# Moving output, transposes, weighted sums and the last denominators within the blocks of a fused attention kernel

## The diff under test

Within a block of 32 tiles, the batches of weighted sums are now 2 steps after tile 16, 3 after tile 24 and 3 after tile 5 of the next block (before: 3 after 13, 3 after 24, 2 after 2). The output moves from tile 13 to 11, the transposes back from 24 to 16, the copy of the sums from 3 to 10, and the row of maxima from 28 to 29. The slots run ten ahead of the tiles where they ran eight. In the last block the outputs and transposes of the two blocks before are placed at tiles 11, 16, 20 and 28. VectorE takes over the last two quads of block 14 and its joining, and adds up quads 0 to 4 of block 15, where it added pairs; the rest of the last denominator is summed by TensorE with a matrix of ones, and VectorE copies it.

```diff
...
@@ -140,6 +140,7 @@
+        self.ones = sb("ones", [P, CI])
...
@@ -791,7 +796,8 @@
         quad_in = {k: sem(f"quad_in{k}") for k in (2, 5, 6, 7)}
         folded = [sem(f"folded{b}") for b in range(2)]
         joined = sem("joined")
-        pair_added = sem("pair_added")
+        end_step = sem("end_step")
+        z_mm = sem("z_mm")
         z_ready = sem("z_ready")
         y_ready = sem("y_ready")
         out_mm = sem("out_mm")
@@ -804,26 +810,29 @@
 
 
         STEPS = MT // 4
-        STEPS_AFTER = {13: (0, 1, 2), 24: (3, 4, 5), MT + 2: (6, 7)}
-        AFTER_COPY = 3
-        AFTER_OUT, AFTER_BACK = 13, 24
-        LAST_OUT = 29
+        STEPS_AFTER = {16: (0, 1), 24: (2, 3, 4), MT + 5: (5, 6, 7)}
+        AFTER_COPY = 10
+        AFTER_OUT, AFTER_BACK = 11, 16
+        END_OUT, END_BACK = {11: BLOCKS - 3, 20: BLOCKS - 2}, {16: BLOCKS - 3, 28: BLOCKS - 2}
+        END_ADDED = 5
         SLOTS = 4 * CHUNKS
         SCALE_AFTER_SLOT = 9
         LOW_AFTER_SLOT = (3, 15)
-        LEAD = 8
+        LEAD = 10
         FIRST_LEAD, ROW_AT = 4, 3
-        TWO_AFTER = (3, 9, 15, 21)
-        AFTER_NMAX, AFTER_ROW, AFTER_ROW_COPY = SLOTS - 1 - LEAD, 28, 29
+        TWO_AFTER = (3, 6, 9, 12, 15, 18)
+        AFTER_NMAX, AFTER_ROW, AFTER_ROW_COPY = SLOTS - 1 - LEAD, 29, 29
 
         def out_after(g, t):
 
-            if g >= 2 and t == AFTER_OUT:
-                return [g - 2]
-            return [g - 1] if g == BLOCKS - 1 and t == LAST_OUT else []
+            if g == BLOCKS - 1:
+                return [END_OUT[t]] if t in END_OUT else []
+            return [g - 2] if g >= 2 and t == AFTER_OUT else []
 
         def back_after(g, t):
 
+            if g == BLOCKS - 1:
+                return [END_BACK[t]] if t in END_BACK else []
             return [g - 2] if g >= 2 and t == AFTER_BACK else []
 
         def slots_after(g, t):
@@ -849,7 +858,7 @@
                 turns += [("slot", n) for n in slots_after(g, t)]
                 turns += [("out", f) for f in out_after(g, t)] + [("back", f) for f in back_after(g, t)]
                 turns += [("row", g + 1)] if g + 1 < BLOCKS and t == AFTER_ROW else []
-        turns += [("back", BLOCKS - 2), ("out", BLOCKS - 1), ("back", BLOCKS - 1)]
+        turns += [("z", BLOCKS - 1), ("out", BLOCKS - 1), ("back", BLOCKS - 1)]
         turn_of = {turn: i for i, turn in enumerate(turns)}
 
         def ring_bank(kind, n):
@@ -876,7 +885,9 @@
         def wait_quad_summed(engine, g, k):
 
             if g == BLOCKS - 1:
-                engine.wait_ge(pair_added, 2 * k + 1)
+                engine.wait_ge(end_step, 6)
+            elif g == BLOCKS - 2 and k >= 6:
+                engine.wait_ge(end_step, k - 5)
             elif k in quad_in:
                 engine.wait_ge(quad_in[k], 16 * (g + 1))
             else:
@@ -939,14 +950,11 @@
                     fold(g - 1, 0)
                 add_two(g, 1)
                 add_quad(g, 5)
-                add_quad(g, 6)
+                if g < BLOCKS - 2:
+                    add_quad(g, 6)
                 if g >= 1:
                     fold(g - 1, 1)
                     join(g - 1)
-            add_quad(BLOCKS - 2, 7)
-            fold(BLOCKS - 2, 0)
-            fold(BLOCKS - 2, 1)
-            join(BLOCKS - 2)
 
         @block.tensor
         def _(pe):
@@ -1010,6 +1018,16 @@
                                           gt[:, t, g // CHUNKS * CI:(g // CHUNKS + 1) * CI],
                                           prob[:, prob_slot(g, t), :], start=(s == 0), stop=(s == STEPS - 1))
                 mm.then_inc(pv_done, 1)
+
+            def last_denominator(n, total, j):
+
+                g = BLOCKS - 1
+                if n == 0:
+                    free_bank("z", g)
+                for i in range(4):
+                    mm = nc.tensor.matmul(ps[CI * i:CI * i + CI, ring_bank("z", g), :], ones[:], total[:, i, :],
+                                          start=(n == 0), stop=(n == j))
+                mm.then_inc(z_mm, 1)
 
             def project_out(f):
 
@@ -1088,11 +1106,17 @@
                             weighted_sum(g - 1, s)
                     for s in STEPS_AFTER.get(t, ()):
                         weighted_sum(g, s)
-            for t in sorted(STEPS_AFTER):
-                if t >= MT:
-                    for s in STEPS_AFTER[t]:
-                        weighted_sum(BLOCKS - 1, s)
-            transpose_back(BLOCKS - 2)
+            g = BLOCKS - 1
+            pe.wait_ge(end_step, 5 + END_ADDED - 1)
+            last_denominator(0, quad_sum(g, 0), 3)
+            last_denominator(1, quad(g, 5), 3)
+            pe.wait_ge(exp_done, MT * g + 28)
+            last_denominator(2, quad(g, 6), 3)
+            for s in STEPS_AFTER[max(STEPS_AFTER)][:-1]:
+                weighted_sum(g, s)
+            pe.wait_ge(exp_done, MT * (g + 1))
+            last_denominator(3, quad(g, 7), 3)
+            weighted_sum(g, STEPS - 1)
             project_out(BLOCKS - 1)
             transpose_back(BLOCKS - 1)
 
@@ -1148,26 +1172,54 @@
                     dve.wait_ge(row_mm, m)
                 nc.vector.tensor_reduce(nmax[:, KR:KR + 3 * (KR + ROWS + 1) + 1:KR + ROWS + 1], tmax[:, m % 2], AX_X, ALU.max, negate=True).then_inc(nmax_ready, 1)
 
-            def add_pair(k):
+            def add_late_quad(k):
+
+                g = BLOCKS - 2
+                if k == 6:
+                    dve.wait_ge(quad_in[2], 16 * (g + 1))
+                else:
+                    dve.wait_ge(end_step, 1)
+                dve.wait_ge(exp_done, MT * g + 4 * (k + 1))
+                total = quad_sum(g, 0)[:]
+                nc.vector.tensor_tensor(total, total, quad(g, k), ALU.add).then_inc(end_step, 1)
+
+            def join_late():
+
+                g = BLOCKS - 2
+                first, second = quad_sum(g, 0), quad_sum(g, 1)
+                dve.wait_ge(end_step, 2)
+                nc.vector.tensor_tensor(first[:, 0:2, :], first[:, 0:2, :], first[:, 2:4, :],
+                                        ALU.add).then_inc(end_step, 1)
+                dve.wait_ge(quad_in[5], 16 * (g + 1))
+                nc.vector.tensor_tensor(second[:, 0:2, :], second[:, 0:2, :], second[:, 2:4, :],
+                                        ALU.add).then_inc(end_step, 1)
+                dve.wait_ge(end_step, 4)
+                nc.vector.tensor_tensor(first[:, 0:2, :], first[:, 0:2, :], second[:, 0:2, :],
+                                        ALU.add).then_inc(end_step, 1)
+                dve.wait_ge(end_step, 5)
+                dve.wait_ge(z_ready, g)
+                dve.wait_ge(out_mm, g)
+                nc.vector.tensor_tensor(zsum[:], first[:, 0, :], first[:, 1, :], ALU.add).then_inc(z_ready, 1)
+
+            def add_last_quad(k):
 
                 g = BLOCKS - 1
-                total = quad_sum(g, 0)[:, 0:2, :]
                 if k == 1:
                     dve.wait_ge(z_ready, g - 1)
                 else:
-                    dve.wait_ge(pair_added, k - 1)
-                dve.wait_ge(exp_done, MT * g + 2 * k + 2)
-                pair = prob[:, prob_slot(g, 2 * k):prob_slot(g, 2 * k) + 2, :]
-                first = prob[:, prob_slot(g, 0):prob_slot(g, 0) + 2, :]
-                nc.vector.tensor_tensor(total, first if k == 1 else total, pair, ALU.add).then_inc(pair_added, 1)
-
-            def add_last():
+                    dve.wait_ge(end_step, 4 + k)
+                dve.wait_ge(exp_done, MT * g + 4 * (k + 1))
+                total = quad_sum(g, 0)[:]
+                nc.vector.tensor_tensor(total, quad(g, 0) if k == 1 else total, quad(g, k),
+                                        ALU.add).then_inc(end_step, 1)
+
+            def copy_last_denominator():
 
                 g = BLOCKS - 1
-                dve.wait_ge(pair_added, MT // 2 - 1)
+                dve.wait_ge(z_mm, 4)
                 dve.wait_ge(out_mm, g)
-                total = quad_sum(g, 0)
-                nc.vector.tensor_tensor(zsum[:], total[:, 0, :], total[:, 1, :], ALU.add).then_inc(z_ready, 1)
+                nc.vector.tensor_scalar(zsum[:], ps[:, ring_bank("z", g), :], 1.0, None,
+                                        ALU.mult).then_inc(z_ready, 1)
 
             def normalize(f):
 
@@ -1194,13 +1246,13 @@
                     both.scale_last(dve)
                 if n in LOW_AFTER_SLOT:
                     low_part(nc, dve, both, 6 + LOW_AFTER_SLOT.index(n))
-            dve.wait_ge(consts1_set, 3)
+            dve.wait_ge(consts1_set, 5)
             negated_maxima(0)
             for n in range(SLOTS, SLOTS + FIRST_LEAD):
                 reduce_slot(n)
-            dve.wait_ge(consts1_set, 3)
-
-            for g in range(BLOCKS):
+            dve.wait_ge(consts1_set, 5)
+
+            for g in range(BLOCKS - 1):
                 for t in range(MT):
                     for n in slots_after(g, t):
                         reduce_slot(n)
@@ -1208,12 +1260,20 @@
                         normalize(f)
                     for f in back_after(g, t):
```

(30 more changed lines are left out.)

## The program it belongs to

```python
# layer 0: local attention over a 3x3 window, result x
# layer 1, non-local attention, b=16, c=64, h=w=64, Ci=32:
g_x = _proj(x, Wg, bg).transpose(0, 2, 1)
theta_x = _proj(x, Wt, bt).transpose(0, 2, 1)
phi_x = _proj(x, Wp, bp)
f = jnp.einsum('bnd,bdm->bnm', theta_x, phi_x)
f_div_C = jax.nn.softmax(f, axis=-1)
y = jnp.einsum('bnm,bmd->bnd', f_div_C, g_x)
y = y.transpose(0, 2, 1).reshape(b, Wg.shape[0], h, w)
W_y = jnp.einsum('od,bdhw->bohw', Ww, y) + bw[None, :, None, None]
return W_y + x
```

## Where the time went without the edit

| what | value |
|---|---|
| time, median of 3 | 643.08 us |
| profiled execution, its time | 643.83 us |
| its span on the slowest core | 642.0 us |
| spans of the 8 cores | 628.9 to 642.0 us |
| busy PE / DVE / ACT / POOL | 613.8 / 485.0 / 328.0 / 426.5 us |
| granted clock of TensorE, 220 to 615 us / 615 to 642 us | 1.00 / 0.81 |
| chain of waits, 420 to 479 us: output L1022 and L1023, 16 matmuls | 1.85 us |
| the same: transposes back L1031, four | 0.66 us |
| the same: row of maxima L994, four | 0.44 us |

### Its profile

The page is one execution under the profiler, slowest core; times in us unless marked ns, Lnnn a source line. Parts: engine busy times, 40 slices in busy tenths (PEclk is TensorE's granted clock), DMA queues, the critical chain, the costliest instruction groups (busy, mean ns, idle before and its releaser), DMA issues.

```text
span 642.0 us, 10365 instructions; the slowest of 8 cores (628.9 to 642.0 us)
## 1 busy us (share of the span) xinstructions
PE 613.8 (96%) x4012; PEld 349.4 (54%) x4012; DVE 485.0 (76%) x752; ACT 328.0 (51%) x616; POOL 426.5 (66%) x243
## 2 busy tenths in 40 slices
PE   9989999798999999999999999999999999999893
PEld 3345455466766555555655556555555565555442
DVE  2487786998798878778777787778778787788395
ACT  2140312313115777566765676657666575666750
POOL 3026686889522468697777867787778776877750
PEclk9998888887876999999999999999999999999996
DMA  8520000002455697697876979769697696977901
GB/s 184 113 64 15 1 2 2 2 2 58 103 120 115 138 186 160 140 188 148 173 160 127 194 142 189 148 130 199 137 192 146 134 196 132 189 148 149 188 17 26
DMA packets 15441, 77.94 MB, mean 121 GB/s; under 512 B 2528, under 2 KB 2528, under 8 KB 7520
## 3 DMA queue, kind: packets, MB, share of 16 engines
q0 software_dynamic: 8640, 62.92, 48.8%
q1 hardware_dynamic: 6464, 14.08, 10.0%
q10 hardware_dynamic: 288, 0.27, 0.2%
HBM read 5.96 MB, written 2.10 MB: 13 GB/s over the span
## 4 chain that ended last, share of the span: by engine, by line
PE 71%; DVE 20%; ACT 4%; issue 3%; POOL 2%; DVEq 0%; POOLq 0%
PE ps L1009 17%; PE ps L1076 15%; PE ps L985 12%; DVE tmax L1142 11%; PE ps L597 6%; DVE quads_late L1162 4%; PE ps L614 3%; PE ps L645 3%; PE ps L1022 2%; PE ps L1023 2%; PE ps L646 2%; DVE av L408 2%; ACT prob L1129 2%; PE ps L676 2%; PE ps L1031 1%
## 5 line engine op out<-in xcount | busy, mean ns | idle before, releaser
L1142 DVE TENSOR_REDUCE tmax<-ps 128x1 f32<-128x512 f32 x512 | 312.6, 682 | 87.7 <-PE ps L985 87.6
L1129 ACT ACTIVATE prob<-ps 128x512 f32<-128x512 f32 x512 | 263.8, 630 | 151.3 <-PE ps L1076 150.7
L1076 PE MATMUL ps<-th,ph 100*128 100x512 f32 x512 | 218.1, 430 | 4.6 <-ACT prob L1129 1.4
L985 PE MATMUL ps<-ph,th 96*128 96x512 f32 x512 | 214.2, 421 | 0.2
L1076 PEld LDWEIGHTS ps<-th,ph 100*128 100x128 f32 x512 | 97.0, 190 | 101.4 <-ACT prob L1129 39.5
L901 POOL TENSOR_TENSOR quads_late<-prob 128x2048 f32<-128x2048 f32 x22 | 100.5, 4570 | 39.8 <-ACT prob L1129 39.8
L1009 PE MATMUL ps<-prob,gt 128*32 128x512 f32 x1024 | 120.0, 597 | 0.0
L985 PEld LDWEIGHTS ps<-ph,th 96*128 96x128 f32 x512 | 99.7, 195 | 23.0 <-DVE tmax L1142 9.0
L549 POOL TENSOR_TENSOR acc<-acc,av 128x512 f32<-128x512 f32 x49 | 63.3, 1292 | 22.5 <-DVE av L408 18.4
L408 DVE TENSOR_TENSOR av<-ps,vp 128x512 f32<-128x512 f32 x72 | 47.7, 685 | 20.4 <-PE ps L646 20.4
L918 POOL TENSOR_TENSOR quads_late<-quads_late 128x1024 f32<-128x1024 f32 x22 | 59.3, 2698 | 3.7 <-DMA quads_late<-prob 3.7
(11 more groups left out here) (92 smaller groups left out, 549.2 us busy)
## 6 DMA issues: line engine op xcount, KB each, us to landing
quads_late<-prob POOLq DMA_DIRECT2D x44, 1024.0 KB, 7.5
quads_early<-prob POOLq DMA_DIRECT2D x16, 1024.0 KB, 8.3
xw<-in_x SPq DMA_DIRECT2D x16, 297.0 KB, 6.1
out_dram<-osb SPq DMA_DIRECT2D x16, 128.0 KB, 2.3
th<-kp SPq DMA_DIRECT2D x16, 64.0 KB, 2.0
ph<-kp SPq DMA_DIRECT2D x16, 64.0 KB, 2.0
th<-kp SPq DMA_DIRECT2D x2, 512.0 KB, 8.5
ph<-kp SPq DMA_DIRECT2D x2, 512.0 KB, 9.3
```

The source lines that it names most:

```text
L985: nc.tensor.matmul(ps[:, ring_bank("slot", n), :], th[j][0:KR, q0:q0 + P], ph[j][0:KR, (k // 4) * CH:(k // 4 + 1) * CH], start=True, stop= ...
L1076: nc.tensor.matmul(ps[:, n % SCORE_BANKS, :], ph[j][0:KR + ROWS, t * P:(t + 1) * P], th[j][0:KR + ROWS, cols], start=True, stop=True).then ...
L1129: nc.scalar.activation(prob[:, prob_slot(g, t), :], ps[:, (MT * g + t) % SCORE_BANKS, :], ACT.Exp).then_inc(exp_done, 1)
L1142: nc.vector.tensor_reduce(tmax[:, m % 2, k % 4, k // 4:k // 4 + 1], ps[:, ring_bank("slot", n), :], AX_X, ALU.max).then_inc(max_free, 1)
```

## Expected

The prediction took TensorE to bound the attention blocks. From 643.1 us it subtracted 12.5 for waits in the blocks and 5 at the end: 625.6, say 626 us, range 618 to 636.

## Timing with the edit

New time over old: 0.972, so faster.

The changed kernel takes 625.8 us (median) against 643.2 us before: ratio 0.972, 95% interval 0.970 to 0.975, 17.4 us less. The profiled execution took 625.57 us, with a span of 623.7 us. In the sections on the runs, medians are over executions whose slowest core had a mean granted clock of about 0.94; executions in which every core had about 0.98 (some 11 us shorter) or in which the four cores of one die had 0.80 to 0.84 (675 to 693 us) are left out.

What follows compares the result with a forecast made beforehand.

Steps and rivals of the forecast that it cites:

- TensorE's own work as the floor: Attention blocks: TensorE's matmuls and restarts add up to 25.8 us of a block's 27.1 us.
- the remaining 1.3 us: Each attention block: the part of its 27.1 us beyond TensorE's own work, taken to be waits.
- How much of the waits would go: Attention blocks: about 0.9 of 1.3 us saved in some 14 blocks, 12 to 13 us.
- The row: Block start: first score waits for ScalarE's row copy; the moved row lets it finish in time; no separate size.
- The wait for a ring bank: Before the transposes back: eleven pairs at 0.47 us outrun VectorE's 0.61 us reductions and end waiting; no separate size.
- The copy of the sums: Close behind a batch it holds up a score; moved, it falls in the output's 1.85 us; no separate saving.
- The end: Last block: about 27 us of TensorE work with restarts against 33.6; 5 us saved, allowing for a lower clock.
- allowance for a lower clock: Last block: the saving was put at 5 us to allow for a lower clock there; no separate size.
- the final projection: After the last block: the final projection and store were to stay as they were.
- The 27 us: Last block, TensorE: 32 scores 7.5, eleven steps and four denominators 13.5, two outputs and two transposes 5, with restarts.

## Review

### Why the prediction was right

**The cause of the gain.** The changed kernel takes 625.8 us instead of 643.2 because each steady block of 32 tiles lost 1.27 us to TensorE's waits, and loses next to nothing now: its period fell from 27.09 to 25.83 us, and twelve such periods make 15.2 of the 18.3 us between the spans. With the new places inside the blocks alone, and the old last block, the kernel took 627.6 us.

**TensorE's own work as the floor.** The prediction added up TensorE's matmuls and restarts to 25.8 us a block and called the remaining 1.3 us waits. The period came out at 25.83 us, and with VectorE's reductions cut from 0.68 to 0.55 us it stayed at 25.83. Within the sum two small errors cancel: the transposes back were put in at 0.66 us, of which 0.22 was itself part of the wait (they take 0.44 now), and the scores behind the row of maxima still take some 0.3 us more than their own work. The forecast could be close because the floor came from durations of the trace, matmul by matmul, and not from the 96% of busy time. The Trainium skill warns of this in Trainium Kernel Development and Optimization, section Best Practices: to judge the distance to the roofline by MFU and by the weight loads' busy share, not by the matmuls'. This case's trace agrees: the matmuls' share was 96% while a steady block lost 4.7% of its time, and is 97% now, while that of the weight loads went from 54 to 57%.

**How much of the waits would go.** The prediction took 0.9 of 1.3 us in 14 blocks, 12.5 us. All 1.27 went, in twelve periods, and another 0.5 in the block after them, 15.9 us with the first blocks. This term was undersized by 3.4 us: the prediction gave no reason for leaving 0.4 us, and none of the new places made a wait that shows.

**Which wait was which.** The prediction named three waits: for a ring bank before the transposes back, of the first score of a block for ScalarE's copy of the row of maxima, and of a score for the copy of the sums. By what each old place costs when it is put back into the changed kernel:

| put back | period, us | more than in the changed kernel | time, us |
|---|---|---|---|
| nothing | 25.83 | | 625.8 |
| batches at tiles 13, 24, 2 with 3, 3, 2 steps | 26.47 | 0.64 | 635.0 |
| row of maxima at tile 28 | 26.17 | 0.35 | 630.2 |
| transposes back at tile 24 | 25.96 | 0.13 | 626.8 |
| copy of the sums at 3, besides the old batches | 26.58 | 0.11 more than with the batches | 635.9 |
| batches of 3, 3, 2 steps at the new tiles | 25.81 | none | 628.1 |

The row was read rightly: score 0 of the next block waits for ScalarE's exponential 29 and the copy behind it, 0.60 us each, and a row transposed before score 29 gains nothing for that while it delays score 29 by 0.44 us. One tile later it falls into the exponential.

The wait for a ring bank was read rightly too, and is half of the gain: in the kernel before, with its reductions shortened and nothing moved, the period fell from 27.09 to 26.47 us. The ring is the four PSUM banks that slots (the scores for the next block's maxima), rows, outputs and transposes back take in turn. VectorE needs 0.61 us for a slot that TensorE makes, with a score, in 0.47, and catches up during batches, which use no bank of the ring. In the kernel before eleven such pairs stood between a batch and the transposes back, which need the bank of the eighth slot. These eight reductions took 4.89 us in the chain, and the transposes behind them more than their 0.44:

```profile
...
456.40 0.66 PE ps L1031 x4
```

What cured it was not the transposes' own move. With them back at tile 24 the period rose by 0.13 us only, as eight pairs stand before them there. With the old batches and everything else new it rose by 0.64: nine pairs then stood before the output and eleven, with the addition of the transposed output (0.67 us), behind the next batch, and TensorE waited for banks at both. In the new order the output comes behind six pairs, eight pairs share their stretch with the small reduction, and the longest stretch, thirteen pairs, has nothing but reductions and ends in a batch. The sizes 2, 3, 3 give nothing; the tiles 16, 24 and 5 do. The Trainium skill advises in Perfetto Trace Analysis, section Matmuls, to rotate independent matmul groups through different PSUM banks so that one group's evacuation overlaps the next group's matmuls. The trace agrees, and shows a limit: both kernels rotate over the same four banks, and TensorE waits for one before the transposes in the kernel before and not in the changed one.

The copy of the sums holds a score up by 0.3 us in the kernel before with shorter reductions. Put back besides the old batches it cost 0.11, as it took the place of the output's wait.

The four prices add up to 1.23 of 1.27 us, but they were measured in company, not one by one from the kernel before, and moving the output from tile 13 to 11 was not tried alone.

**The end.** This term was oversized. The prediction gave it 5 us: TensorE's own work of 27 us in the last block, where the kernel before took 33.6 from the last exponential of block 14 to the denominator, less an allowance for a lower clock; and nothing for the final projection. From ScalarE's last copy of a row of maxima (at 597.72 us before, 581.84 after) to the end the slowest cores took 44.3 and 41.9 us, 2.4 less, and the medians of the eight cores 44.3 and 41.2. The whole kernel and the one without the new end differ by 1.8 us (627.6 against 625.8, on two chips). The 27 us failed for two reasons.

First, each of the 32 scores of the last block was priced at 0.235 us, 7.5 in all, as if they ran beside ScalarE. From 583.10 us to the end of the sums at 616.13, the scores with the waits between them take 13.1 us of the chain (five of them, 2.76 us, at the lower clock). ScalarE is three score banks behind at most, so it stands still during every batch and every output, and afterwards gives TensorE one bank in 0.5 us; three scores in a row took 1.48 us at the full clock.

Second, the clock: twelve matmuls of weighted sums took 4.80 us instead of 2.71, in a stretch with a granted clock of 0.62. On core 6 of the same execution, where it was 1.00 in that stretch, the end took 40.4 us instead of 41.9. The allowance for it was too small. In the kernel with the new end and the old places the same end took 39.0 us on a core where the clock held, 5.3 less than before, and 44.7 to 44.9 on four cores where it fell.

The rest of the gain at the end lies where the prediction said that nothing would change, in the final projection: 1.99 us for its 16 matmuls after, 3.66 before. The windows of before and of after:

```profile
632.00:639.00 7.00, 4.73 (x20) 4.20 (x20) 2.53 (x6) 0.00 (x0) 0.00 (x0) 0.50 0.10 21
```

```profile
583.00:592.00 9.00, 8.67 (x33) 3.00 (x33) 8.93 (x4) 4.43 (x10) 7.40 (x2) 0.62 0.31 64
...
616.00:622.00 6.00, 2.69 (x24) 2.28 (x20) 1.30 (x3) 0.59 (x1) 0.00 (x0) 0.90 0.00 0
```

(The third figure from the right is the granted clock.) Before, TensorE waited for VectorE twice, with 0.63 us of work between:

```profile
629.94 0.63 PE L1031 MATMUL ps<-consts,yn 128*128 128x128 f32 x4 [3.02 <-DVE yn L1179]
633.06 0.66 PE L1022 MATMUL ps<-consts,ysb 128*128 128x65 f32 x2 [2.49 <-DVE zsum L1170]
```

The projection then ran at 0.50, the lower of its two levels. After, TensorE worked on sums and denominators until 0.75 us before the projection, and this ran at the full level. The cores bear it out. In the kernel before six of eight had both waits, and took 8.9 to 9.0 us from the projection on; the other two, one with the 2.49 us alone and one with 0.82, had the projection at the full level and took 7.3 and 6.8. With the new end all eight took 6.8 to 7.3 us, and with the new end and the old places 6.8 to 7.4. The Trainium skill, TensorE: Matmul & The Clock Gate, section What's actually happening, says that "the default state is throttled, and activity releases the throttle"; the trace agrees. So the denominators moved to TensorE paid for themselves less by ending VectorE's chain (from the last row copy to the projection, 35.4 us became 34.0 in the median core) than by keeping TensorE's clock up (8.94 us became 7.15).

The total, 625.8 against 626 us predicted, was so close by luck, as two errors cancel: 3.4 us too little in the blocks, 2.6 too much at the end.

**What stays open.** With the old batches the period is 26.38 us in the first six of the twelve blocks and 26.57 in the last six; this was not explained. Nor is it shown why the clock falls in the last block on some cores and not on others that run the same program: on the slowest core of the changed kernel TensorE had waited for ScalarE for 0.22 and 0.60 us before it fell, and otherwise worked.

### What to carry to other kernels

Where a busy engine feeds a slower consumer through a small ring, add up the producer's own work for one period from single durations; what the period exceeds it by is the most that a new order of the same jobs can give, and here the whole of it was had. Place the batches that let the consumer catch up by the consumer's other work, and by who needs a bank next: long stretches where it has none and a batch follows, short ones where it normalises or adds, or where another user of the ring follows. At the end of a kernel, price a chain by the engine that paces each job there (here ScalarE, through three banks), and look at what TensorE does just before its last matmuls: here idling for 3.02 and 2.49 us there nearly doubled their time (3.66 us against 1.99).

### What the runs showed of the hardware

The cores of the kernel before, which execute the same program, differed by up to 13.1 us, and not in the blocks. The windows of two cores of the kernel before:

```profile
core 5: us, PE busy (x) PEld busy (x) DVE busy (x) ACT busy (x) POOL busy (x), PEclk, DMA share, GB/s
60.00:150.00 90.00, 85.02 (x929) 49.47 (x929) 73.97 (x89) 25.02 (x37) 68.21 (x56) 0.81 0.01 2
240.00:330.00 90.00, 89.11 (x505) 50.94 (x505) 69.72 (x122) 57.87 (x114) 70.03 (x34) 1.00 0.79 159
```

```profile
core 7: us, PE busy (x) PEld busy (x) DVE busy (x) ACT busy (x) POOL busy (x), PEclk, DMA share, GB/s
60.00:150.00 90.00, 77.59 (x962) 46.47 (x959) 80.73 (x100) 27.80 (x42) 74.72 (x63) 1.00 0.04 10
240.00:330.00 90.00, 89.27 (x513) 51.46 (x513) 68.08 (x119) 56.40 (x112) 70.66 (x34) 1.00 0.81 164
```

During layer 0 the granted clock was 0.81 on core 5 and 1.00 on core 7, whose first row copy came 12.7 us earlier (182.69 against 195.43 us). In the attention blocks both had 1.00, and the same period of 27.09 us. Which cores it met changed from run to run: cores 0, 1, 4 and 5 in this execution, cores 4 to 7 in that of the changed kernel. A comparison of whole times has to look at this first; the period of a steady stretch didn't depend on it.
